# Scores of a two-block transformer: products on 32-row tiles of TensorE in pairs instead of block-diagonal keys

## The edit

The block-diagonal matrix and its DMAs go. Each score product contracts the 32 rows (27 for the maximum) of one head, in pairs on neighbouring row tiles that write two PSUM banks; the two kinds of score products of two sequences are issued in turn, and the loops of the maximum run one slot ahead for the first half. The heads of a half and the order of the columns follow. K is evacuated by ScalarE, and q and k are split by one instruction each. Products of a zero tile (keep_warm) stand in the prologue and in the slots that have no qkv. In the prologue, loads, clears and the modulation of the first three sequences come in another order and partly on other engines. The diff, cut:

```diff
+            load(X[:, 0, :], x[0, :, :], x_in[0])
             load_ada(0, 0)
-            sp.wait_ge(cleared, 1)
-            load(cT[:, 0, :], cond_t[0:P, :], cond_in)
-            load(cT[0:R, 1, :], cond_t[P:C, :], cond_in)
+            sp.wait_ge(wada_cleared, 1)
             load(wada[0:R + 2, 0, 1, :], w_ada[0, P:, :], wada_rest_in[0])
-            load_ada(0, 1)
-            load(X[:, 0, :], x[0, :, :], x_in[0])
             sp.wait_ge(cleared, 2)
             load_qkv(0)
-            load(consts[:], marks, const_in)
+            load_ada(0, 1)
+            for k, (b0, b1) in enumerate(((1, FIRST_NORMS), (FIRST_NORMS, B))):
+                load(X[:, b0:b1, :], x[b0:b1, :, :].rearrange("b t c -> t b c"), x_in[k + 1])
+            sp.wait_ge(wada_cleared, 2)
             load(wada[0:R + 2, 1, 1, :], w_ada[1, P:, :], wada_rest_in[1])
             for half in range(2):
                 load_ada(1, half)
-            load(X[:, 1:B, :], x[1:B, :, :].rearrange("b t c -> t b c"), x_in[1])
             store_ada(0)
             load_mod1(0)
             sp.wait_ge(cleared, 3)
             load_fc1(0)
             load_proj(0)
...
-            def move_k(n):
-
-                if n < 3:
-                    sp.wait_ge(pool_cleared, n + 2)
-                sp.wait_ge(kt_evac, n + 1)
-                if n >= 3:
-                    sp.wait_ge(s2_done[1], n - 2)
-                for j in range(4):
-                    r = slice(HP * j, HP * (j + 1))
-                    load(KBD[r, n % 3, :, j * T:(j + 1) * T].bitcast(F32),
-                         KT[r, n % 2, :].rearrange("p (g t) -> p g t", g=G).bitcast(F32), kbd_in[n % 3])
-
             for l in range(L):
                 for b in range(B):
-                    move_k(B * l + b)
+                    sp.wait_ge(kt_evac, B * l + b + 1)
...
+            def evac_kt(n):
+                act.wait_ge(tk_done, n + 1)
+                if n >= 3:
+                    act.wait_ge(s2_done[1], n - 2)
+                nc.scalar.copy(KT[:, n % 3, :], b6[:]).then_inc(kt_evac, 1)
...
+            nc.scalar.dma_start(cT[:, 0, :], cond_t[0:P, :]).then_inc(cond_in, 16)
+            act.wait_ge(cleared, 1)
+            nc.scalar.dma_start(cT[0:R, 1, :], cond_t[P:C, :]).then_inc(cond_in, 16)
+            act.wait_ge(mhalf_set, 1)
+            nc.scalar.activation(table[:], mhalf[:], ACT.Exp)
+            nc.scalar.dma_start(consts[:], marks).then_inc(const_in, 16)
             act.wait_ge(cond_in, 32)
             nc.scalar.activation(ce[:], cT[:], ACT.Exp, scale=-1.0).then_inc(silu_e, 1)
-            for part in range(2):
+            for part in (1, 0):
                 high_weights(part, 0, raw_q, wq, 3 * C, raw_q_in, wq_hi)
-            act.wait_ge(mod1_first_mm, 1)
-            nc.scalar.copy(MOD1[:, 0, :], b6[:, 0:3 * C]).then_inc(mod1_first, 1)
...
-            slot(0, FIRST)
+            high_part(0)
             finish_ada(0)
-            act.wait_ge(dve_cleared, 2)
+            evac_ht(0, 0)
+            high_part(1)
             act.wait_ge(pool_cleared, 1)
-            for i in (-2, -1):
-                slot(0, i)
+            split_qkv(0)
+            evac_kt(0)
+            evac_q1(0)
+            evac_ht(1, 1)
+            high_part(2)
+            split_qkv(1)
...
+            def modulate_first(q):
+
+                k, bank = q % 2, first_mods_bank[q]
+                dve.wait_ge(stats_done, q + 1)
+                dve.wait_ge(mods_mm, q + 1)
+                link(nc.vector.scalar_tensor_tensor(out=h1m[:, k, :], in0=X[:, q, :], scalar=mv[:, k, 0:1],
...
                                                     op0=ALU.subtract, op1=ALU.mult))
-                dve.wait_ge(rstd_done, 1)
-                nc.vector.scalar_tensor_tensor(out=hf[:, 0, :], in0=h1m[:, 0, :], scalar=rstd[:, 0:1],
-                                               in1=MOD1[:, 0, 0:C],
+                dve.wait_ge(rstd_done, q + 1)
+                if q >= 2:
+                    dve.wait_ge(hs_lo, q - 1)
...
-                                            v[:, :, D:2 * D].bitcast(F32), ALU.subtract)
-                nc.vector.memset(heads(QK[:, n % 3, 0, :])[:, :, MAX_HI:MAX_LO + 1].bitcast(F32),
-                                 0.0).then_inc(lo_done, 1)
...
-                if 0 <= i + 1 < B:
-                    evac_kt(n + 1)
-                if 0 <= i < B:
+                if l > 0 and i == 0:
                     neg_max(i, n, 0)
                 if l > 0 and i == 1:
                     residual2(l - 1, GB + 2)
                 if 0 <= i - 2 < B:
                     normalise(n - 2)
+                if 0 <= i < B and (l > 0 or i > 0):
+                    neg_max(i, n, 1)
+                    split_max(n)
...
                 if 0 <= i + 2 < B:
                     low_qk(n + 2)
+                if 0 <= i and i + 1 < B:
+                    neg_max(i + 1, n + 1, 0)
...
-            nc.vector.memset(cT[:], 0.0).then_inc(cleared, 1)
+            nc.vector.memset(cT[:, 1, :], 0.0).then_inc(cleared, 1)
+            nc.vector.memset(warm[:].bitcast(F32), 0.0).then_inc(warm_ready, 1)
...
-            nc.vector.memset(QK[:, :, 0, :].bitcast(F32), 0.0)
             stats(0, 0)
-            link(nc.vector.memset(QK[:, :, 1, :].bitcast(F32), 0.0))
-            for third in range(3):
-                last = nc.vector.memset(heads(QK[:, third, 1, :])[:, :, MAX_HI:MAX_LO + 1].bitcast(F32), 1.0)
-            last.then_inc(dve_cleared, 1)
-            modulate_first()
             dve.wait_ge(const_in, 16)
             nc.vector.tensor_copy(ident_r[:], ident).then_inc(ident_ready, 1)
+            link(nc.vector.tensor_scalar(neg_low[:], low_row, -1.0, None, ALU.mult))
+            modulate_first(0)
+            low_part(0)
+            stats(0, 1)
             low_weights_first()
+            modulate_first(1)
+            stats(0, 2)
+            low_qk(0)
+            modulate_first(2)
             link(nc.vector.memset(o[:], 0.0))
             nc.vector.memset(o[:, C:C + 1], 1.0)
+            stats(0, 3)
+            neg_max(0, 0, 0)
+            neg_max(0, 0, 1)
+            low_qk(1)
+            split_max(0)
...
+            def keep_warm(bank, times):
+
+                for _ in range(times):
+                    nc.tensor.matmul(bank[:], warm[:], warm[:].unsqueeze(1).broadcast_to([P, BANK // P, P]),
+                                     start=True, stop=True)
...
+            def max_scores(b, n, half, g):
+
+                for k in range(2):
+                    r, c = rows_of(half, k, 3 * D), slice(g * T, (g + 1) * T)
+                    last = nc.tensor.matmul(s1_bank(b, half)[:, k * BANK + g * T:k * BANK + (g + 1) * T],
+                                            Q1T[r, n % 2, c], KT[r, n % 3, c], start=True, stop=True)
+                if g == G - 1:
+                    last.then_inc(s1_done[half], 1)
+
+            def exp_scores(n, half, g):
+
+                for k in range(2):
+                    r, c = rows_of(half, k), slice(g * T, (g + 1) * T)
+                    last = nc.tensor.matmul(S2[:, k * BANK + g * T:k * BANK + (g + 1) * T], KT[r, n % 3, c], Q2T[r, c],
+                                            start=True, stop=True)
+                if g == G - 1:
...
+            def first_scores(n):
+
+                if n == 0:
                     pe.wait_ge(ada_ready, 1)
-                elif b == 0 and half == 0:
+                else:
                     pe.wait_ge(gelu_done, MT * NG * (n // B))
-                if half == 0:
-                    pe.wait_ge(kbd_in[n % 3], 64 * (n // 3 + 1))
-                    pe.wait_ge(q1_evac, n + 1)
-                    if n > 0:
-                        pe.wait_ge(max_done[1], n)
-                elif b > 0:
+                    pe.wait_ge(max_done[1], n)
+                pe.wait_ge(kt_evac, n + 1)
...
+            def pair_x(i, n):
+
+                if i == 1:
+                    pe.wait_ge(max_done[1], n)
+                pe.wait_ge(q2_evac, n)
+                if n > 1:
+                    pe.wait_ge(exp_done[1], n - 1)
+                if i < B:
                     pe.wait_ge(max_done[0], n + 1)
-                for k in range(2):
-                    g = 2 * half + k
-                    last = nc.tensor.matmul(s1_bank(b, half)[:, k * BANK:(k + 1) * BANK], Q1T[:, n % 2, g * T:(g + 1) * T],
-                                            KBD[:, n % 3, g, :], start=True, stop=True)
-                last.then_inc(s1_done[half], 1)
+                for g in range(G):
+                    exp_scores(n - 1, 0, g)
+                    if i < B:
+                        max_scores(i, n, 1, g)
+
+            def pair_y(i, n):
+
+                if i > 0:
+                    pe.wait_ge(exp_done[0], n)
+                if i + 1 < B:
+                    pe.wait_ge(kt_evac, n + 2)
+                    pe.wait_ge(q1_evac, n + 2)
+                    pe.wait_ge(max_done[1 if i > 0 else 0], n + 1)
+                for g in range(G):
```

(193 more changed lines are left out.)

102 lines of the change are left out of this document (41 added, 61 removed).

## The computation

```python
ada = silu(c) @ W_ada + b_ada                   # six vectors of 144 for each sequence
shift1, scale1, gate1, shift2, scale2, gate2 = split(ada, 6)
h = layer_norm(x) * (1 + scale1) + shift1
q, k, v = heads(h @ W_qkv + b_qkv)              # 16 heads of 9
attn = softmax(q @ k.T / 3)                     # 128 x 128 for each head and sequence
x = x + gate1 * ((attn @ v) @ W_proj + b_proj)
h = layer_norm(x) * (1 + scale2) + shift2
x = x + gate2 * (gelu(h @ W_fc1 + b_fc1) @ W_fc2 + b_fc2)
```

## Baseline

| what | before |
|---|---|
| median of 3 runs | 210.96 us (208.35 to 211.09) |
| profiled execution, its span | 211.03 us, 209.2 us |
| TensorE (PE) busy | 184.5 us, 88% |
| VectorE (DVE) busy | 124.7 us, 60% |
| ScalarE (ACT) busy | 119.4 us, 57% |
| GpSimd (POOL) busy | 100.5 us, 48% |
| chain that ended last | PE 69%, DVE 14%, POOL 5%, issue 5%, ACT 4% |
| score products with the maximum subtracted (L860) | 256, 11% of the chain |
| score products for the maximum (L836) | 64, 8% of the chain |
| row maximum on VectorE (L657) | 32, mean 1223 ns |
| K evacuation on VectorE, 128x512 (L653) | 16, mean 687 ns |
| Q evacuation on ScalarE, 128x512 (L455), in one slot | 587 ns |
| granted clock, 30 to 38 us, share of full | 0.64 |
| granted clock, 46 to 209.2 us, share of full | 1.00 |

### Its profile

One profiled execution on the slowest core, in us unless ns is written; L12 is line 12 of the kernel. 1 busy time (PEld: TensorE's weight loads), 2 busy tenths in 40 slices (PEclk: granted clock), 3 DMA queues, 4 the chain that ended last, 5 costly groups with the idle time before them and its releaser, 6 DMA issues.

```text
span 209.2 us, 4627 instructions
## 1 busy us (share of the span) xinstructions
PE 184.5 (88%) x1592; PEld 150.1 (72%) x1592; DVE 124.7 (60%) x334; ACT 119.4 (57%) x249; POOL 100.5 (48%) x250
## 2 busy tenths in 40 slices
PE   0866579999999999997989889999999899988994
PEld 0245459888878776875778788888878686866994
DVE  6763365477798577454523677766887757434223
ACT  2224345685775675756634677578567556657230
POOL 8467744537683324473377624557853232632000
PEclk9999995799999999999999999999999999999999
DMA  4808422242353320140800212335233200000101
GB/s 119 256 24 280 118 50 54 66 102 73 99 119 115 97 53 0 49 146 2 265 3 9 67 27 52 91 110 129 56 94 94 79 15 0 3 0 2 42 17 56
DMA packets 19061, 15.88 MB, mean 76 GB/s; under 512 B 1870, under 2 KB 18646, under 8 KB 19038
## 3 DMA queue, kind: packets, MB, share of 16 engines
q1 hardware_dynamic: 19038, 15.58, 27.2%
HBM read 10.57 MB, written 0.81 MB: 54 GB/s over the span
## 4 chain that ended last, share of the span: by engine, by line
PE 69%; DVE 14%; POOL 5%; issue 5%; ACT 4%; DMA 1%; POOLq 0%; SPq 0%; DVEq 0%; ACTq 0%
PE S L860 11%; PE S L836 8%; PE bank L875 8%; PE S L918 7%; PE bank L936 7%; PE bank L901 6%; DVE nm L657 6%; PE bank L795 5%; PE bank L785 4%; PE bank L844 4%; PE bank L807 3%; PE bank L817 2%; PE bank L1027 2%; PE bank L887 2%; DVE QK L665 1%
## 5 line engine op out<-in xcount | busy, mean ns | idle before, releaser
L657 DVE TENSOR_REDUCE nm<-S 128x8 f32<-128x1024 f32 x32 | 39.0, 1223 | 10.5 <-PE S L836 9.6
L467 ACT ACTIVATE Pr<-S 128x1024 f32<-128x1024 f32 x32 | 33.1, 1035 | 10.2 <-PE S L860 10.2
L860 PE MATMUL S<-Q2T,KBD 128*128 128x128 f32 x256 | 36.4, 287 | 0.5 <-ACT Pr L467 0.5
L372 POOL TENSOR_TENSOR HS<-hf,HS 128x128 fp32r<-128x128 f32 x30 | 13.9, 462 | 45.3 <-ACT HS L430 45.3
L860 PEld LDWEIGHTS S<-Q2T,KBD 128*128 128x128 f32 x256 | 32.9, 200 | 1.3 <-ACT Pr L467 1.1
L836 PE MATMUL S<-KBD,Q1T 128*128 128x512 f32 x64 | 23.5, 456 | 0.5 <-DVE nm L657 0.5
L936 PE MATMUL bank<-w,GE 128*128 128x144 f32 (+1 forms) x160 | 22.7, 289 | 0.6 <-DVE HS L627 0.5
L918 PE MATMUL S<-HTM,w 128*128 128x512 f32 x80 | 23.1, 414 | 0.1
L936 PEld LDWEIGHTS bank<-w,GE 128*128 128x128 f32 (+1 forms) x160 | 21.1, 190 | 1.8 <-ACT GE L495 1.0
L875 PE MATMUL bank<-Pr,V 128*32 128x128 f32 x512 | 20.9, 281 | 0.0
L785 PE MATMUL bank<-ident_r,HS 128*128 128x128 f32 x96 | 14.4, 262 | 5.1 <-POOL HS L374 3.1
(11 more groups left out here) (102 smaller groups left out, 332.6 us busy)
## 6 DMA issues: line engine op xcount, KB each, us to landing
MOD<-ada_scratch SPq DMA_DIRECT2D x11, 432.0 KB, 3.9
KBD<-KT SPq DMA_DIRECT2D x64, 64.0 KB, 2.1
MOD<-ada_scratch SPq DMA_DIRECT2D x2, 864.0 KB, 5.7
wada<-in_w_ada SPq DMA_DIRECT2D x4, 216.0 KB, 3.3
raw<-in_w_fc SPq DMA_DIRECT2D x2, 288.0 KB
w<-in_w_fc SPq DMA_DIRECT2D x2, 288.0 KB
out_x<-X SPq DMA_DIRECT2D x8, 72.0 KB, 1.6
X<-in_x SPq DMA_DIRECT2D x1, 504.0 KB, 5.2
```

The costliest lines, as they stand in the source:

```text
L372: nc.gpsimd.tensor_tensor(hs[:, LO_A:LO_A + P], h[:, 0:P], hs[:, 0:P].bitcast(F32), ALU.subtract)
L467: nc.scalar.activation(Pr[:, half * HALF:(half + 1) * HALF], S2[:], ACT.Exp, scale=SCALE).then_inc(exp_done[half], 1)
L657: nc.vector.tensor_reduce(nm[:, half * H // 2:(half + 1) * H // 2], s1_bank(b, half)[:].rearrange("p (h t) -> p h t", t=T), AX.X, ALU.max, ...
L860: last = nc.tensor.matmul(S2[:, k * T:(k + 1) * T], KBD[:, n % 3, g, j * T:(j + 1) * T], Q2T[:, g * T:(g + 1) * T], start=True, stop=True)
```

## Forecast, written ahead of the run

TensorE was taken as the bound in a layer's middle slots. From 211 us, 14 (slots), 4 (keys' wait) and 2.5 (clock) came off and 1 (zero products) was added: 191.5, predicted as 191 us, range 182 to 202.

## On the chip

Run time went down by 12.6%.

The changed kernel takes 183.77 us (median of 4 runs, 183.33 to 186.57) against 211.03 us. Where runs of one kernel differ in the granted clock, those at the higher one are compared, here with a ratio of 0.8738 (0.8630 to 0.8847), and the whole spread is given. The profiled execution took 183.41 us, its span 181.5.

What follows compares the result with a forecast made beforehand.

Steps and rivals of the forecast that it cites:

- 1.7 (two at once): Score products of a middle slot: with two row tiles side by side, 32 products take about 1.7 us, 1.2 less.
- 0.85 (four at once): Score products of a middle slot: with four row tiles side by side, 32 products take 0.85 us.
- the prediction's own rival: Slots: row tiles do not overlap, 0.5 us more per slot, ending near 214 us; no chance of its own given.
- Slots of 6.5 us: Middle slots of a layer: 6.5 us instead of 7.49, 1.0 less, over 14 of 16 slots 14 us.
- 4 us of the keys' wait: Prologue: K no longer travels by DMA; of 5.8 us before the first score products, 4 are counted as saved.
- 2.5 us of clock: Prologue: warm-up products spare the low clock over the slow stretch, saving about 2.5 us.
- the prediction's sum: Whole kernel: 211 - 14 - 4 - 2.5 + 1 = 191.5 us.
- the cost of zero products: Prologue: the added zero products of 512 columns cost about 1 us on the path.
- the prediction's two terms: Zero products in the prologue: about 2.5 us saved by the clock, against about 1 us of cost.
- K on ScalarE: Slots: VectorE loses the K evacuation, 0.69 us; ScalarE gains about 0.59 and comes to about 5.8 us.
- the hop through DMA: Prologue: K's transfers begin at 19.96 us, first score products at 25.72; dropping them was counted as 4 us saved.

## Looking back

### Why the prediction was right, and where its sizes were off

**Main cause: four 32-row tiles of TensorE work at once.** The prediction set out from 2.87 us for the score products of a slot and hoped for 1.7 (two at once) or 0.85 (four at once). They take 1.2, two groups of 0.60, with two kinds of products on four tiles. When every score product contracted 128 rows (zeros for K) and nothing else changed, the kernel took 212.5 us, when it contracted 64 (zeros too), 196.0, and as it is 183.8. Without the overlap the whole change would have gained nothing over 211.0 us, which is also what the prediction's own rival said: no overlap, about 214 us. The Trainium skill states this in TensorEngine Tiling (Array Packing), Overview: up to twice the rate for a contraction of 64 rows, up to four times for 32. The traces agree in kind, with 0.11 us per product, per pair and per four, and 1.8, 1.0 and 0.6 us for 16. What 0.60 us holds beyond four steps of 0.11 stands at the two ends of a group: its first step takes 0.16 us (24.18 to 24.34), and from its last products to the qkv products on all rows it takes 0.21 (24.57 to 24.78). With 128 rows in the score products that last step was 0.11.

**Slots of 6.5 us: right.** The prediction expected 6.5 us for a slot that took 7.49, 1.0 us less in 14 slots, 14 us. From the first to the fifth slot's products lay 25.82 us, 6.46 each. The slots of both layers saved 17.1 us; about 2.1 of that is the first slot, 9.57 us before at a low clock and 6.31 after, beyond the 1.2 that its neighbour saved. So 15 us remain. The way there was another in part: the score products saved 1.7 us per slot and not 1.2, and the slot did not follow them all the way, as TensorE now stands idle in it (busy for 5.86 of 6.33 us, before for all of 7.49).

**The prologue was sized too low.** This is the step that failed in size: the prediction counted 4 us of the keys' wait and 2.5 us of clock. Measured are 8.7 us up to the first products with the maximum subtracted, and those 2.1 us of the first slot. The prediction looked only at the 5.86 us between K's evacuation, the copy out of PSUM (ended 19.86), and its first products (25.72); now 14.11 and 14.74, 0.63 us, so 5.2 us of wait are gone. But K itself is also ready 5.75 us earlier, which the prediction left out: the modulation is read from PSUM without a copy, the first qkv products start at 10.42 in place of 14.84 us, and they take 1.03 in place of 1.94. Of these 11.0 us 2.3 are given back before the first products with the maximum subtracted. The edits of the prologue were not tried one by one; of two of them the runs say something. Without the zero products the first score products still start at 14.83 us, so these products are not what brought them forward. With the keys sent through DMA again, behind other loads of the same queue, they start at 22.56, 7.8 us later.

Of the 27.7 us between the two profiled spans the prediction's sum had 19.5; the rest are 4.3 us of the prologue and its clock, 1 in the slots, 1.9 between the layers and at the end, and 1 that it had set down as the cost of zero products.

**Zero products: the sign of their account was right, the size was not.** The prediction set them down as 1 us of cost and 2.5 us of clock. Without them the fastest run took 187.47 us, so they are worth about 4 us where the prediction's two terms come to 1.5; three more, at lower mean clocks, took 190.5 to 194.1. In the fastest the granted clock was 0.56 in the first slot, 0.88 from 58 to 72 and 0.83 from 140 to 150 us. TensorE had stood idle before these falls, for 1.82 us up to 18.30 and 0.77 up to 23.73, and in the slots without qkv for 0.85 us up to 60.95 and up to 143.65. The kernel before kept a clock of 1.00 in its late slots, with products of 128 rows.

**K on ScalarE: no gain.** The prediction took 0.69 us from VectorE and gave 0.59 to ScalarE. With K back on VectorE the kernel took 182.1 to 182.3 us, less than 1% away.

**The keys' transfer costs in the slots too.** The prediction priced the hop through DMA for the prologue alone. Put back into the new order it makes the kernel 232.2 us: 13.4 us more up to the first products with the maximum subtracted, and about 2 us more in every slot. The granted clock was 0.70 up to those first products and 0.78 in the slots of the first layer, so the price holds lost clock too, and no run separates the two. In a slot 3.95 us pass from K's copy to the products, because the maximum's products now use a K in the slot that evacuates it. The kernel before used it a slot later and hid the hop (DMA has 1% of its chain). So dropping the block-diagonal matrix and its transfers is a condition of the new order, and what the old one paid for it was products of 128 rows.

**What limits the slots now stays open.** ScalarE is busy for 5.98 of 6.33 us, and in the slots that also split the weights of fc1 the chain goes through GpSimd:

```profile
38.89 2.08 POOL w L354 x5
...
45.98 2.21 POOL w L358 x5
```

The Trainium skill says in TensorEngine Tiling (Array Packing), Performance Considerations, that after a fourfold speedup of TensorE the copy out of PSUM may become the bottleneck. The trace agrees only so far as ScalarE, which does most of it, is the fullest engine after TensorE (123.0 and 161.5 of 181.5 us). But when K's copy, 0.59 us per slot, was taken off ScalarE, the kernel gained less than 1%, so its load alone is not shown to be the limit.

### What to carry to other kernels

A contraction of 32 rows or fewer is worth laying out so that four products on different row tiles stand in one group; here they also write four different PSUM banks, and no run tried fewer. Two independent kinds of products can share the array. Check with a variant of full rows what the overlap is worth. When a faster stage leaves gaps in TensorE, look at the granted clock of those stretches before counting the gain, and count what a dropped transfer frees in the order of the work, not only its latency.

### What the runs showed of the hardware

Row tiles take their products independently of the order of issue: with eight products of two tiles queued ahead, those of the other two started 0.02 us later, and the kernel took 184.18 in place of 183.77 us. A change from products on row tiles to products on all rows has a price of about 0.10 us: 0.21 us to the next start where 0.11 is the step otherwise. And the granted clock is no full account of the first microseconds: up to 16.8 us the kernel before shows 1.00, yet its first qkv products took 1.94 us, twice the 0.94 that they took in a later slot.
